# The end of a quantile graph layer reordered, with three more un-permute tiles and one mask fewer on VectorE

**Profile.** One profiled execution on the slowest core, in us unless ns is written; L12 is line 12 of the kernel. 1 busy time (PEld: TensorE's weight loads), 2 busy tenths in 40 slices (PEclk: granted clock), 3 DMA queues, 4 the chain that ended last, 5 costly groups with the idle time before them and its releaser, 6 DMA issues.

```text
span 97.1 us, 3812 instructions; the slowest of 8 cores (94.8 to 97.1 us)
## 1 busy us (share of the span) xinstructions
PE 79.2 (82%) x1562; PEld 64.3 (66%) x1562; DVE 76.1 (78%) x298; ACT 65.2 (67%) x156; POOL 22.7 (23%) x77
## 2 busy tenths in 40 slices
PE   0094797679899999969999999799999887999800
PEld 0071254229356799969999999679997845698800
DVE  3595069576997999999999999999999999940510
ACT  6007867920985699946999999699795994592000
POOL 7999696000000630000009008600000000000000
PEclk9999999975999999999999999999999999589997
DMA  1999999100000049240021000000000000000030
GB/s 25 209 252 297 314 331 351 65 1 12 0 0 7 8 41 188 72 91 24 11 85 57 7 3 7 0 7 0 7 0 0 7 0 0 0 3 7 0 108 20
DMA packets 2987, 6.35 MB, mean 65 GB/s; under 512 B 1110, under 2 KB 1430, under 8 KB 2966
## 3 DMA queue, kind: packets, MB, share of 16 engines
q1 hardware_dynamic: 2966, 6.06, 22.9%
HBM read 5.51 MB, written 0.54 MB: 62 GB/s over the span
## 4 chain that ended last, share of the span: by engine, by line
PE 39%; DVE 18%; DMA 13%; ACT 13%; SPq 5%; POOL 3%; issue 3%; POOLq 1%; DVEq 0%
DMA adj_in_sb<-in_adj 13%; PE ps L1616 13%; DVE gather_hot L877 9%; SPq L567 4%; PE ps L1647 4%; PE ps L1725 3%; PE ps L1566 3%; PE ps L1691 2%; ACT diag L1401 2%; POOL weighed L724 2%; PE ps L1676 2%; PE ps L1506 2%; PE ps L1661 2%; ACT onehot L1319 1%; POOL weighed L732 1%
## 5 line engine op out<-in xcount | busy, mean ns | idle before, releaser
L1616 PE MATMUL ps<-h_parts,gather_hot 128*128 128x64 bf16 x480 | 15.0, 193 | 0.8 <-issue 0.8
L1616 PEld LDWEIGHTS ps<-h_parts,gather_hot 128*128 128x128 f16 x480 | 14.4, 98 | 1.1 <-issue 1.1
L1037 DVE TENSOR_TENSOR arena<-arena 128x256 f32<-128x256 f32 (+5 forms) x45 | 14.2, 338 | 0.9
L1284 ACT ACTIVATE signs<-adj_in_sb,below 128x1024 f16<-128x1024 f32 x8 | 9.2, 1150 | 7.6 <-DMA adj_in_sb<-in_adj 7.4
L1045 DVE TENSOR_TENSOR arena<-arena 128x256 f32<-128x256 f32 (+5 forms) x42 | 13.6, 343 | 0.0
L1514 PE MATMUL ps<-eyes,ones_h 128*128 128x256 f16 x47 | 9.7, 366 | 4.7 <-POOL key_rows L637 4.7
L1616 PE MATMUL ps<-h_parts,adj_in_sb 128*128 128x64 bf16 x384 | 12.2, 193 | 0.0
L1616 PEld LDWEIGHTS ps<-h_parts,adj_in_sb 128*128 128x128 f16 x384 | 11.7, 98 | 0.6 <-issue 0.5
L1514 PEld LDWEIGHTS ps<-eyes,ones_h 128*128 128x128 f16 x47 | 6.0, 135 | 7.1 <-POOL key_rows L637 4.7
L1401 ACT ACTIVATE diag<-ident,wgt 128x128 f32<-128x128 f32 x27 | 8.3, 397 | 0.0
L724 POOL TENSOR_TENSOR weighed<-arena,wgt 128x64 f32<-128x64 f32 (+1 forms) x8 | 3.3, 443 | 21.0 <-DVE wgt L1013 16.1
(11 more groups left out here) (217 smaller groups left out, 152.9 us busy)
## 6 DMA issues: line engine op xcount, KB each, us to landing
adj_in_sb<-in_adj SPq DMA_DIRECT2D x8, 512.0 KB, 10.4
placed_rows<-turned_rows SPq DMA_DIRECT2D x1, 640.0 KB, 5.5
x_sb<-in_x SPq DMA_DIRECT2D x1, 256.0 KB, 3.0
place_row<-turned_rows SPq DMA_DIRECT2D x1, 256.0 KB, 3.2
table<-h_sb SPq DMA_DIRECT2D x1, 256.0 KB, 2.0
out<-yb SPq DMA_DIRECT2D x2, 128.0 KB, 2.8
arena<-small SPq DMA_DIRECT2D x4, 2.0 KB
b_rows<-in_L_gnn_b SPq DMA_DIRECT2D x1, 32.0 KB, 4.3
```

The costliest lines, as they stand in the source:

```text
L1037: firsts.append(larger and note(nc.vector.tensor_tensor(exchange_at(k, m, c, larger), exchange_at(k, m, c, first), exchange_at(k, m, c, se ...
L1284: act.activation(signs[:, t, :], adj_in_sb[:, t, :], ACT.Sign, bias=below[:, 0:1], accum_out=acc[:, t:t + 1]).then_inc(signed, 1)
L1616: last = nc.tensor.matmul(gathered_ps[bank_of[g]][:, j, :], hot[:, t, j * P:(j + 1) * P], h_parts[:, t, part, :], start=(t, j, part) == (0 ...
```

**Timings so far.**

| | before |
|---|---|
| time, median of 3 runs (lowest to highest) | 99.23 us (99.01 to 100.66) |
| the profiled execution: time, span of its slowest core | 98.85 us, 97.1 us |
| spans of the 8 cores | 94.8 to 97.1 us |
| TensorE busy | 79.2 us (82%) |
| VectorE busy | 76.1 us (78%) |
| ScalarE busy | 65.2 us (67%) |
| GpSimd busy | 22.7 us (23%) |
| mean granted TensorE clock, slowest core | 0.958 |
| `diag` matrices by ScalarE, 27 of them | 8.3 us, 397 ns each |
| un-permute tiles by ScalarE: 6 Abs, 6 Relu | 6.9 us, 6.9 us |

**Reference program.**

```python
h = jnp.maximum(_layernorm(x, axis=-1), 0.0)
adj_d = _dilate_adj(adj, mask)                      # drops some neighbours of nodes with more than 10
vals = jnp.where((adj_d > 0)[..., None], h[:, None, :, :], big)
sv = jnp.sort(vals, axis=2)
for tau, wt in zip([0.25, 0.5, 0.75], [0.25, 0.5, 0.25]):
    pos = jnp.clip(tau * (mf - 1.0), 0.0)           # mf: number of neighbours
    lo, hi = floor(pos), ceil(pos)
    agg = agg + wt * (gather(lo) * (1.0 - frac) + gather(hi) * frac)
out = h + agg
y = (relu(out @ W1 + b1) @ W2 + b2) * mask
result = x + y
```

**Patch.** Un-permute tiles 2, 7 and 0 move from ScalarE to VectorE, and VectorE makes tiles 3, 7, 2 and 0 behind `weigh_top` (tile 6 stays where it was). The last of the eight masks of gather group 6 moves from VectorE to ScalarE, in the place of an un-permute tile. ScalarE makes the seven `diag` matrices of the top class in three portions, each matrix with a signal of its own, and its order of sums, hidden layers and parts is rearranged. TensorE's filler products (`keep_busy`) at the end go; the un-permute products of tiles 4, 5 and 6 are spread between the layers' products, and those of tiles 3, 7 and 2 follow the top sum in that order.

```diff
--- before.py
+++ after.py
@@ -130,8 +130,9 @@
         return [(P, len(whole))] + sorted(steps, key=lambda step: -step[0])
 
     SUMMED_BY_POOL = [3, 4]
-    UNPLACE_BY_SCALAR = [4, 5, 1, 2, 7, 0]
-    UNPLACE_BY_VECTOR = [6, 3]
+    UNPLACE_BY_SCALAR = [4, 5, 1]
+    UNPLACE_BY_VECTOR = [6, 3, 7, 2, 0]
+    EARLY_BY_VECTOR = UNPLACE_BY_VECTOR[:1]
     HOT_BUFFERS, HOT_COLS = 4, 7
 
     BATCHES = [[3, 4], [1, 2], [5], [0]]
@@ -149,7 +150,7 @@
 
     columns = [len(group) for group in GROUPS]
     assert max(columns) <= HOT_COLS
-    SCALAR_HOTS = {1: 5, 2: 1}
+    SCALAR_HOTS = {1: 5, 2: 1, 6: 1}
     ROWS = 4
 
 
@@ -1267,11 +1268,13 @@
             read_flags()
             sort_together([(2, 0)])
             sort_together([(1, 0)], {2: [decide]})
-            for r in UNPLACE_BY_VECTOR:
+            for r in EARLY_BY_VECTOR:
                 unplace_tile(r)
             sort_together([(5, 0)])
             sort_together([(0, 0)])
             weigh_top()
+            for r in UNPLACE_BY_VECTOR[len(EARLY_BY_VECTOR):]:
+                unplace_tile(r)
             split_last()
             finish()
             with dve.If(general_taken(dve) > 0):
@@ -1349,6 +1352,19 @@
                     act.activation(h_own[:, r0:r0 + nt, :], own_ps[stage][:, r0:r0 + nt, :], ACT.Copy)
                     last = act.activation(wires(k)[:, slots, :, :], own_ps[stage][:, r0:r0 + nt, :], ACT.Copy)
                 last.then_inc(own_wired, 1)
+
+            def scalar_late_hot(i):
+                g = 6
+                n = columns[g]
+                done = 3 + scalar_hots_before[g] + i
+                t = T - SCALAR_HOTS[g] + i
+                act.wait_ge(rows_out, rows_through[g])
+                act.wait_ge(scalar_hot_ready, done)
+                act.activation(off_row[1][:, 0:n * P], keys_of(g), ACT.Abs, bias=node_key[:, t:t + 1],
+                               scale=-1.0).then_inc(off_ready, 1)
+                act.wait_ge(off_ready, done + 1)
+                act.activation(hot_buffers[g % HOT_BUFFERS][:, t, 0:n * P], off_row[1][:, 0:n * P],
+                               ACT.Relu, bias=ones_f[:, 0:1], scale=-1.0).then_inc(scalar_hot_ready, 1)
 
             def scalar_gather_hot(g):
 
@@ -1397,10 +1413,15 @@
 
                 r0, nt, _ = CLASSES[k]
                 for t in range(nt):
-                    for r in (TOP_BY_PE if k == TOP else range(ranks_of(k))):
+                    for r in range(ranks_of(k)):
                         last = act.activation(diag[:, diag_no(k, t, r), :], ident[:, :], ACT.Copy,
                                               scale=wgt[:, r0 + t, r:r + 1])
                 last.then_inc(diag_ready[k], 1)
+
+            def top_matrices(a, z):
+                for r in TOP_BY_PE[a:z]:
+                    act.activation(diag[:, diag_no(TOP, 0, r), :], ident[:, :], ACT.Copy,
+                                   scale=wgt[:, 0, r:r + 1]).then_inc(diag_ready[TOP], 1)
 
             def sums_of(n):
                 r0, nt = batch_tiles[n]
@@ -1460,7 +1481,7 @@
             take_gathered(5)
             act.wait_ge(weights_in, 64)
             sums_of(0)
-            unplace_tiles(3, 1)
+            scalar_late_hot(0)
             hidden_of(0)
             weight_matrices(2)
             take_gathered(6)
@@ -1468,20 +1489,20 @@
             weight_matrices(1)
             take_part(0, 1)
             weight_matrices(5)
+            top_matrices(0, 3)
+            sums_of(1)
             take_part(0, 2)
-            weight_matrices(0)
-            sums_of(1)
-            unplace_tiles(4, 1)
+            sums_of(2)
+            top_matrices(3, 5)
             hidden_of(1)
-            sums_of(2)
+            hidden_of(2)
             take_part(1, 0)
-            hidden_of(2)
+            take_part(2, 0)
             take_part(1, 1)
-            take_part(2, 0)
+            take_part(2, 1)
             take_part(1, 2)
-            take_part(2, 1)
             take_part(2, 2)
-            unplace_tiles(5, 1)
+            top_matrices(5, len(TOP_BY_PE))
             sums_of(3)
             hidden_of(3)
             with act.If(general_taken(act) > 0):
@@ -1655,7 +1676,7 @@
                 into = sum_ps[n % 2][:, 0, :]
                 pe.wait_ge(sums_out, n - 1)
                 nc.tensor.matmul(into, h_own[:, 0, :], ident[:, :], start=True, stop=False, skip_group_check=True)
-                pe.wait_ge(diag_ready[TOP], 1)
+                pe.wait_ge(diag_ready[TOP], len(TOP_BY_PE))
                 for i in TOP_BY_PE:
                     pe.wait_ge(top_final, max(1, top_ends.get(top_where[i], 0)))
                     nc.tensor.matmul(into, G[:, top_where[i], 0, :], diag[:, diag_no(TOP, 0, i), :],
@@ -1725,12 +1746,12 @@
                                 last = nc.tensor.matmul(
                                     out_ps[half][:, t, :],
                                     unplace[:, r, node * P:(node + 1) * P],
-                                    y_parts[:, r, part, :], start=(n, t, r, part) == (0, 0, r0, 0),
+                                    y_parts[:, r, part, :], start=(t, r, part) == (0, batch_tiles[0][0], 0),
                                     stop=False, skip_group_check=True)
 
             def unplace_last():
 
-                pe.wait_ge(scalar_unplace_ready, UNPLACE_BY_SCALAR.index(0) + 1)
+                pe.wait_ge(unplace_ready, UNPLACE_BY_VECTOR.index(0) + 1)
                 for part in range(3):
                     pe.wait_ge(last_split, part + 1)
                     for half in range(2):
@@ -1802,28 +1823,27 @@
             subtract_part(0, 0)
             sum_class(1)
             subtract_part(0, 1)
-            unplace_batch(0)
             sum_class(5)
             hidden_layer(1)
+            unplace_batch(0, 4)
             hidden_layer(2)
             last_layer(1)
-            keep_busy(3, 3)
+            unplace_batch(0, 5)
+            last_layer(2)
             subtract_part(1, 0)
-            last_layer(2)
-            keep_busy(2, 3)
+            unplace_batch(0, 6)
+            subtract_part(2, 0)
             subtract_part(1, 1)
-            subtract_part(2, 0)
-            keep_busy(2, 3)
             subtract_part(2, 1)
             unplace_batch(1, 1)
             sum_top()
-            unplace_batch(1, 2, [0])
+            unplace_batch(1, 3, [0])
             hidden_layer(3)
-            unplace_batch(1, 2, [1])
-            unplace_batch(1, 3, [0])
+            unplace_batch(1, 3, [1])
+            unplace_batch(2, 7, [0])
             last_layer(3)
-            unplace_batch(1, 3, [1])
-            unplace_batch(2)
+            unplace_batch(2, 7, [1])
+            unplace_batch(1, 2)
             unplace_last()
             with pe.If(general_taken(pe) > 0):
                 pe.wait_ge(all_stored, 1)
```

**Predicted.** ScalarE was taken to bound the end before, VectorE after: 85.4 + 0.15 + 3.58 = 89.1 instead of 91.8, 2.7 us at best, less about 0.6 us for TensorE's clock, leaving 2.1 us; forecast 97.1 us, between 96.2 and 98.8.

**Effect.** The kernel now needs 2.5% less time.

The changed kernel takes 96.47 us (median of 6 executions, 96.0 to 97.09), the kernel before 99.12 us (median of 6, 98.76 to 100.66). The ratio is 0.975 with a 95% interval of 0.971 to 0.979.

The account below looks back on a forecast made before the run.

Parts of the forecast that it names:

- The limit at VectorE: Top sum: after the change it would wait for VectorE, which has no idle time before its last sum.
- VectorE's part complete at 85.07: VectorE ahead of the top sum: one mask (0.56 us) and one tile (0.44 us) fewer, 85.07 instead of 86.07.
- the middle batches done at 82.1: Ahead of the top sum: middle batches split and their tile 1 placed at about 82.1.
- let the top sum end at 85.4: End of the top sum: TensorE's last two products follow VectorE's part, ending at about 85.4 instead of 88.21.
- The 0.15 us for a wait on the first late un-permute tile: Behind the top sum: of four tiles made there, only the first can hold TensorE, for about 0.15 us.
- what follows the top sum: From the top sum to the last product: the same products remain, 3.58 us.
- the clock's term: TensorE near the top sum: about 0.6 us taken off the gain, as fillers go and TensorE waits about 1 us.
- ScalarE as the limit before: Before the top sum: ScalarE's seven matrices (2.05 us) and mask tile hold hidden layers; two masks, about 2.3 us each, go.
- The forecast's way to a slower kernel: Top sum and all behind it, 5.91 us, at 1.2 GHz: 3.2 us later, 102.4 us; slower had chance 0.05.

**Why the prediction was right, and where its steps were off.**

The prediction was 97.1 us, between 96.2 and 98.8; measured were 96.47 us, inside the range. Two of its steps were off.

**The main cause.** Before the change TensorE came too late to the top sum (the sum of tile 0, which needs VectorE's last sort), and the change takes that lateness away, moves VectorE's end forward and keeps TensorE's clock up. At a full clock the top sum ended 1.27 us behind VectorE's last step before, and 2.1 to 2.5 us behind it where the clock had fallen; after the change it ends 0.54 us behind it, as in every run in which TensorE waited for VectorE at a full clock. So TensorE was 0.7 us late, and 1.5 to 2.0 us where its clock had fallen. The new order of the lists of ScalarE and TensorE removes this, and VectorE's relief (one mask and one tile fewer ahead of its last sort) moves the limit that then binds. Measured from the end of the last gather group to the last product, a core took 20.94 us before at a full clock, 20.2 us with the new order and VectorE's old load, and 19.3 us with the change: 0.7 us for the order and 0.9 us for VectorE's relief. On top, five of eight cores of the kernel before spent 3 to 4 us of this end at a granted clock of 0.50 and took 21.8 to 22.2 us; with TensorE's longest wait filled with useless products, all eight took 20.94 us. After the change no core showed a fall there. On core 0, the slowest before, that is 0.7 us for the order, 0.9 us for VectorE's relief and 0.9 us for the clock: 2.5 us, where the times of the kernels differ by 2.65.

**The limit at VectorE: right, with small errors.** The prediction said that the top sum would then wait for VectorE, and it does. It had VectorE's part complete at 85.07 (measured on the same core 85.19: the mask and the tile saved 0.56 and 0.40 us, and VectorE began this stretch 0.08 us later) and the middle batches done at 82.1 (TensorE reached the top sum at 82.17). It then let the top sum end at 85.4, 0.33 us behind VectorE's last step; it ended at 85.73, 0.54 us behind. TensorE idles until the first result of the last sort layer is there (0.98 us) and then needs 1.71 us for 14 products and 0.44 us for four more. The 0.15 us for a wait on the first late un-permute tile came, as 0.17 us, but only at a weight load and not at the products; what follows the top sum took 3.58 us, as predicted. In all, 2.7 us were forecast ahead of the clock's term, and 2.48 us were measured on this core.

**ScalarE as the limit before: the step that was mis-sized.** The prediction read the chain of waits to mean that ScalarE makes seven matrices and a mask tile and only then lets the hidden layers go on, and counted two masks of 2.3 us taken off. With the 2.3 us tile ahead of the hidden layer moved away alone, the time from the last gather group to the last product fell by 0.23 us at a full clock, and the ratio of the kernel times was 0.997 (0.993 to 1.001). The chain names the releaser that came last and not how close the next one is: the hidden layer's product stood in TensorE's list behind 72 un-permute products and another sum, which kept TensorE busy without a gap for 4.1 us, and ended about 0.3 us before ScalarE was free. Moving work off ScalarE could pay little until TensorE's own list was reordered. The total suffered little, because it was not summed from ScalarE's savings but from the limit that binds afterwards, VectorE.

**The clock: a loss that did not come.** The prediction took off 0.6 us, because the fillers go and TensorE waits ahead of the top sum. Nothing of it came: TensorE waited 0.98 us there, and the granted clock was 1.00 on all eight cores up to the last product. This term is the larger part of why the measured time lies 0.6 us below the 97.1. The prediction also left unsaid that the 2.7 us were counted from a core whose clock had fallen before the change, so that about 0.9 us of them were the clock coming back; at a full clock the change was worth only about 1.6 us. That useful un-permute products now stand where TensorE waited fits this, though only useless products were tested in that place. The risk was real all the same. Without the fillers the old order took 100.08 us, ratio 1.010 (1.004 to 1.016), with the clock down on all eight cores. And with VectorE's load put back into the changed kernel TensorE's wait grew from 0.98 to 1.86 us, the clock fell on five of eight cores, and the time was 98.55 us: 0.9 us of added work cost 1.7 us by the ratios. That the changed kernel stayed clear of this rests in part on luck, as the prediction had no number for how long a wait the clock bears. The forecast's way to a slower kernel, with the top sum and all of the tail at 1.2 GHz, stayed away: with VectorE's load put back the clock was at 1.00 again by 88 us. The nearest to it was one core of the kernel before with VectorE relieved alone, at 0.50 from 82 to 88 us and 2.6 us longer in this end.

In the last 20 us of these runs the granted clock was 0.50 or 1.00, with mixed numbers only where a stretch holds both. The Trainium skill, "TensorE: Matmul & The Clock Gate", section "What's actually happening", names the two states of the clock gate: 4 of 8 pulses passed, 1.2 GHz, and 8 of 8, 2.4 GHz, never 5, 6 or 7. The traces agree: 0.50 and 1.00.

What stays open: the new order was not taken apart into ScalarE's list and TensorE's list, and in the run of the order alone un-permute tile 0 stayed on VectorE, so that one tile's share is not known separately. How often the clock falls in executions that were not profiled is not known either. One core of the changed kernel took 19.04 us where the others took 19.3; VectorE reached its last step 0.25 us sooner there, and why stays open.

**What to carry to other kernels.**

Where two engines meet, write down for each of them when it would arrive if the other were free: speeding up the one that arrives last pays only until the other arrives last (here 0.7 us), and relieving the one that arrives first is worth nothing until the order lets it arrive last (0.00 us alone, 0.9 us together). The chain of waits names only the last releaser; look in the list of the engine that waited for how long its own work would have taken. And compare the granted clock of all cores, not of the slowest alone: with one wait of TensorE filled, the clock stayed up on all eight cores where it had fallen on five.

**What the runs showed of the hardware.**

The kernel before, in one execution, ran its end at a full clock on three cores and with a fallen clock on five, with the same instructions and the same waits (1.05 us on core 6, which kept its clock, and 1.06 us on core 0, which did not). The fall need not lie in the wait: core 0 before waited up to 80.78 us, was at 1.00 up to 82 us and at 0.52 from 82 to 84 us, while TensorE was busy throughout. With VectorE's load put back into the changed kernel, waits of 1.85 and 1.86 us stood on core 0, which kept its clock, and on core 1, which lost it; on core 4 the clock was already down (0.50 from 83.0 to 83.5 us) while TensorE still waited, up to 83.58 us. Where the top sum lay in a fallen stretch in this run, its 14 products took up to 3.10 us in place of 1.71 us.

The same 128 x 1024 mask tile takes VectorE one instruction of 0.48 us, one every 0.42 us when they follow each other, and ScalarE two of 1.14 and 1.15 us, 2.3 us in all. Four of them placed behind VectorE's last step of the path cost nothing.
